# The opening of a two-layer attention and mixture-of-experts kernel: group-by-group normalization, router rows ahead of the first values, weight folds beside the expert choice

**Profile.** One profiled execution on the slowest core, in us unless ns is written; L12 is line 12 of the kernel. 1 busy time (PEld: TensorE's weight loads), 2 busy tenths in 40 slices (PEclk: granted clock), 3 DMA queues, 4 the chain that ended last, 5 costly groups with the idle time before them and its releaser, 6 DMA issues.

```text
span 1147.2 us, 16791 instructions
## 1 busy us (share of the span) xinstructions
PE 1033.6 (90%) x6152; PEld 886.9 (77%) x6152; DVE 692.5 (60%) x1494; ACT 528.7 (46%) x1095; POOL 405.5 (35%) x385
## 2 busy tenths in 40 slices
PE   3558899999999984788899999999999999999993
PEld 3347788888888863577788898988888888888882
DVE  7578777777777857688754644474766200137862
ACT  4424654555545536642344545445453233345641
POOL 1036544554455450000333322322231345432344
PEclk9779999999999997996999999999999999999997
DMA  9914335555565337525477655545234679889961
GB/s 302 275 51 147 92 102 175 161 163 176 159 199 187 121 100 246 171 85 234 117 276 289 245 192 188 193 178 199 106 129 185 217 266 341 322 317 335 394 269 65
DMA packets 120401, 228.65 MB, mean 199 GB/s; under 512 B 14938, under 2 KB 103914, under 8 KB 115328
## 3 DMA queue, kind: packets, MB, share of 16 engines
q1 hardware_dynamic: 106448, 189.31, 47.9%
q0 software_dynamic: 13872, 38.27, 10.2%
HBM read 166.98 MB, written 62.79 MB: 200 GB/s over the span
## 4 chain that ended last, share of the span: by engine, by line
PE 74%; DVE 12%; ACT 6%; DMA 3%; issue 2%; POOL 1%; SPq 1%; ACTq 0%; POOLq 0%; DVEq 0%
PE PS L1302 20%; PE PS L1312 20%; PE PS L1201 6%; PE PS L1086 4%; PE PS L1036 4%; PE PS L1140 3%; PE PS L1095 2%; PE PS L1167 2%; PE PS L1211 2%; PE PS L1178 2%; PE PS L1153 2%; PE PS L1277 1%; PE PS L1288 1%; DVE KB L1478 1%; ACT XN L2182 1%
## 5 line engine op out<-in xcount | busy, mean ns | idle before, releaser
L1302 PE MATMUL PS<-xgT,WE 128*128 128x256 f32 (+1 forms) x1248 | 256.2, 363 | 4.3 <-ACT hT L2251 3.6
L2251 ACT ACTIVATE hT<-PS,WE 128x256 f32<-128x256 f32 (+1 forms) x312 | 140.2, 454 | 237.0 <-PE PS L1302 233.9
L1302 PEld LDWEIGHTS PS<-xgT,WE 128*128 128x128 f32 x1248 | 220.3, 191 | 33.1 <-ACT hT L2251 5.7
L1312 PE MATMUL PS<-WE,hT 128*128 128x256 f32 x1104 | 244.6, 379 | 0.0
L1312 PEld LDWEIGHTS PS<-WE,hT 128*128 128x128 f32 x1104 | 207.4, 190 | 27.0
L1905 DVE TENSOR_TENSOR y<-PS,WE 128x512 f32<-128x512 f32 (+1 forms) x38 | 24.3, 639 | 221.4 <-PE PS L1312 221.4
L2351 POOL DMA_INDIRECT xg<-xn_dram,token_of x71 | 74.6, 1051 | 144.4 <-DVE result_of L1821 119.5
L2363 POOL DMA_INDIRECT result<-y,result_of x53 | 53.7, 1013 | 179.1 <-DVE y L1905 172.1
L1036 PE MATMUL PS<-XT,Wf 128*128 128x256 f32 x384 | 95.7, 406 | 3.3 <-ACT Z L2029 3.3
L1036 PEld LDWEIGHTS PS<-XT,Wf 128*128 128x128 f32 x384 | 76.6, 205 | 15.8 <-ACT Z L2029 4.9
L2310 POOL TENSOR_TENSOR prob<-prob,row_sum 128x512 f32<-128x512 f32 x56 | 58.6, 1047 | 60.6 <-DVE row_sum L1516 60.3
(11 more groups left out here) (276 smaller groups left out, 1719.0 us busy)
## 6 DMA issues: line engine op xcount, KB each, us to landing
WE<-in_experts SPq DMA_DIRECT2D x39, 2180.0 KB, 9.4
wgu<-in_w_gate SPq DMA_DIRECT2D x32, 256.0 KB, 2.8
wgu<-in_w_up SPq DMA_DIRECT2D x32, 256.0 KB, 3.1
wdn<-in_w_down SPq DMA_DIRECT2D x32, 256.0 KB, 3.8
result<-zeros SPq DMA_DIRECT2D x16, 512.0 KB, 4.9
xs<-late_dram SPq DMA_DIRECT2D x16, 512.0 KB, 12.7
both<-result SPq DMA_DIRECT2D x16, 512.0 KB, 9.6
table<-zeros POOLq DMA_DIRECT2D x1, 5160.0 KB, 33.1
```

The source lines that it names most:

```text
L1302: m = e.matmul(PS[:, FIRST_H_BANK + nth % HR, 0:rows], W1[n % WR][:, k, c * P:(c + 1) * P], xgT[:, n % 2, k, 0:rows], start=k == 0, stop=k ...
L1312: m = e.matmul(PS[:, u.bank, j * D:(j + 1) * D], hT[:, n % 2, c, j * P:(j + 1) * P], W2[n % WR][:, c, :], start=c == 0, stop=c == KF - 1)
L2251: e.activation(hT[:, n % 2, c, 0:rows], PS[:, FIRST_H_BANK + (KF * n + c) % HR, 0:rows], ACT.Gelu_apprx_tanh, bias=b1[n % WR][:, c:c + 1], ...
```

**Timings so far.**

| what | before |
| --- | --- |
| time, median of 3 runs | 1152.22 us (1151.48 to 1152.24) |
| the profiled execution's own time; its span | 1149.36 us; 1147.2 us |
| TensorE busy | 1033.6 us, 90% of the span |
| VectorE busy | 692.5 us, 60% |
| ScalarE busy | 528.7 us, 46% |
| GpSimd busy | 405.5 us, 35% |
| mean granted TensorE clock | 0.959 |
| eight statistics of a group on VectorE | 10.45 to 14.77 us |
| load of `bn` (`in_attn_b`), the last of those behind `dft_in` | issued at 16.53 us, 6.6 us to landing |
| normalization of the third and fourth group on VectorE | 28.20 to 31.83 us |

**Task.**

```python
def reference(...):
    x = L0_attn_x                       # (4, 1024, 256)
    xn = _layernorm(x)
    s = _L0_attn_ref(xn, ...)           # 16 heads, windows of 64 tokens: qkv, softmax(q k + bias) v, projection
    g = _silu(_L0_ffn_ref(xn, ...))     # router with 32 experts, best one, at most 160 tokens each
    x = x + s * g
    xn = _layernorm(x)
    s = _L1_attn_ref(xn, ...)           # x @ Wq, Wk, Wv, then Fourier transforms of the 256 values
    g = _silu(_L1_ffn_ref(xn, ...))     # 8 experts, best two
    return x + s * g

def _L0_ffn_ref(x, w_router, w_gate, w_up, w_down):
    ...
    logits = xt @ w_router
    probs = softmax(logits)
    top1 = argmax(probs)
    pos = cumsum(one_hot(top1))[arange(T), top1] - 1
    slot = where(pos < C, top1 * C + pos, E * C)
    ...
```

**Modification.**

`start()` normalizes each group of tiles right after its own statistics and no longer two groups later. The logits of the first groups stand ahead of the first queries, and those of the last group ahead of the wait for the first keys. The folds stand between `route0_center` and `route0_count` and no longer in the steps, and `fold_bias_terms` stands behind `q_bias`, ahead of the third group's statistics. No operation is added or removed.

```diff
     def start():
         add("stats", 0, 0)
-        add("stats", 0, 8)
         add("norm", 0, 0)
         turn(0, 0)
+        add("stats", 0, 8)
+        add("norm", 0, 8)
+        turn(0, 8)
+        logits0(0)
+        add("q_bias")
+        add("fold_bias_terms")
         add("stats", 0, 16)
-        add("norm", 0, 8)
-        add("q_bias")
+        add("norm", 0, 16)
+        turn(0, 16)
+        logit_turn(0)
+        logits0(8)
         q(0)
+        add("route0_reset")
+        add("stats", 0, 24)
+        add("norm", 0, 24)
         k(0, LATER)
-        turn(0, 8)
-        add("stats", 0, 24)
-        add("norm", 0, 16)
-        add("norm", 0, 24)
-        add("route0_reset")
-        logits0(0)
-        turn(0, 16)
-        logits0(8)
-        logit_turn(0)
         v(0, LATER)
         turn(0, 24)
         logit_turn(8)
         logits0(16)
+        logits0(24)
         need(("k_out", 0))
-        logits0(24)
         need(("v_out", 0))
         logit_turn(16)
         logit_turn(24)
@@
         add("route0_best")
         add("route0_hot")
         add("route0_center")
+        for n in range(3):
+            for c in range(KD):
+                fold(n, c)
         route0_count()
@@
     def routing():
         fold_v_bias()
         yield
-        for n in range(3):
-            for c in range(KD):
-                fold(n, c)
-                yield
-            if n == 1:
-                add("fold_bias_terms")
         fold_biases()
         yield
```

**After the run.** The edit cost 0.58% of the run time.

The changed kernel takes 1158.86 us (median of six runs, 1157.69 to 1160.12) against 1151.85 us for the kernel before, measured beside it (1147.17 to 1154.32). The ratio is 1.0058, with a 95% interval of 1.0043 to 1.0074: slower by some 6.7 us. The profiled execution took 1158.92 us, its span is 1156.8 us.

A forecast was written before the change was run, and what follows sets the result against it. The prediction took a chain of handovers to bound the first 70 us, with shifts reaching the end. Opening +2 us, folds +3 us and 1.5 us given back made +3.5 us, or 1155.7 us, range 1149.5 to 1160.

The forecast's parts named there:

- What bounds the kernel there: First 70 us: a chain of handovers binds, TensorE is full only later, so a shift reaches the end unless absorbed.
- The opening: From start to choice: last normalization near 41 us instead of 32, choice near 52 us instead of 49.98, +2 us.
- The other waits that it named: Opening: VectorE waits for the load landing at 23.1 us; last logits take the keys' bank, their turn the values'.
- The folds ahead of the count: Between choice and count: fifth fold waits for an eviction behind the exponential; count 4.4 us later, scatters 3 us later.
- What the steps give back: First steps lose six folds, at most 6.2 us of TensorE; VectorE and later scatters limit the return to 1.5 us.
- The sum: Whole kernel: 2 + 3 - 1.5 = +3.5 us, or 1155.7 us.
- The strongest way to the other side: Opening gains 2 us, TensorE binds the first steps, nearly all fold time returns: 4 us, 1148 us; faster by over 0.2%: 0.23.

**Why the prediction was right in its direction and named half of the loss.**

The cause of the outcome is the order of two items in queues that run in order. Each makes an engine on the critical chain wait for one that is not ready. `logit_turn(0)`, which now stands ahead of the last group's statistics, holds VectorE until TensorE has transposed (turned) the first logits: 2.92 us. `route0_center`, which stands ahead of the folds, puts ScalarE's exponential ahead of the evictions that free their banks, so TensorE's fifth fold waits for it, and the count starts 6.26 us behind the end of the scan, VectorE's running count that it needs. With `logit_turn(0)` put behind the last normalization, `route0_center` behind the folds, and all else of the change kept, the kernel took 0.9985 of the time before (0.9968 to 1.0001) instead of 1.0058 (1.0043 to 1.0074).

- **What bounds the kernel there: right.** The prediction said that a chain of handovers sets the first 70 us and that a shift of it reaches the end. With the new opening alone, the choice was 3.5 us late, the first scatter 3.5 us and the first product of the experts, which stands at 143.7 us in the kernel before, 3.6 us; the time was 1.0053 of that before.
- **The opening: mechanism right, size too small.** The prediction had the last normalization near 41 us, the choice near 52 us and a loss of 2 us. In the changed kernel VectorE sat idle for 2.92 us until TensorE had turned the first logits (32.46 us), and the last normalization ended at 40.84 us, as forecast. The other waits that it named are there too, and small: VectorE's for the load of the bias terms (0.97 us, until 22.64 us), TensorE's for ScalarE's evictions of the first keys (2.28 us) and values (1.39 us). But the choice started at 54.73 us, 4.75 us late. The term that was mis-sized is the way from the last normalization to the choice, 13.9 us instead of 11: from 40 to 50 us the granted clock was 0.62, from 50 to 60 us 0.53, near the lower level of 0.50, and each of the two sets of router products on this way took 1.93 us. With `logit_turn(0)` put behind the last normalization, and the folds in the steps, they took 1.07 us each, at 0.92 from 38 to 48 us, and the same way 11.4 us, so they alone are 1.7 of the 2.5 us between the two. The choice started at 48.91 us and the kernel took 0.9988 of the time before.
- **The folds ahead of the count: mechanism right, size too small.** The prediction had the fifth fold wait for the first one's eviction, that wait for the exponential, and the count start 4.4 us late, 3 us after what a warmer clock gives back. By its own terms (61.64 + 0.37 + 2 x 1.03 against 59.48 us) that is 4.6 us, and 3.6 us with the 1 us given back, so a part of the miss is arithmetic. The count started 6.26 us behind the scan. Centring, exponential and eviction took 2.67 us (64.22 to 66.89), close to the 2.6 us forecast. The two folds after them took 3.59 us (66.89 to 70.48), not 2 x 1.03 us: that price came from a row of the steps, with a granted clock of 0.83 from 70 to 80 us; here TensorE had been idle for 5.44 us, and from 66.5 to 70.5 us the clock was 0.50. The count itself took 4.93 us (70.48 to 75.41) instead of 5.75 us (59.48 to 65.23), so the clock gave back 0.8 us and the term was 5.4 us, not 3. With the folds in this place but the opening of before, the kernel took 1.0041 of the time before (1.0022 to 1.0060). The Trainium skill says in "TensorE: Matmul & The Clock Gate", section "Architectural detail: the array is 16× 32×32, not 1× 128×128", that the queues of ScalarE and VectorE are strictly first in, first out; the trace agrees: four evictions whose products were ready stood from 61.4 us on behind an exponential that began at 65.37 us.
- **What the steps give back: the size met by luck, the reason half right.** The prediction counted 1.5 us for the steps without the folds; in the changed kernel it was 1.2 us (10.2 us late at the first scatter, 9.0 us at the first expert product). Other orders with the folds out of the steps don't repeat it: with the old opening the delay grew by 2.4 us there, with both items moved a lead of 1.2 us shrank to 0.7 us. The prediction named VectorE and the scatters as what keeps the rest. VectorE is right: on the chain of work that ended last, from the first scatter to the first expert product, TensorE has 37.7 us and VectorE 23.0 us in the kernel before, 26.7 and 35.7 us in the changed kernel. GpSimd, which runs the scatters, is not on it in either. The clock, which the prediction left out of this step, has a part too: with the folds ahead of the count, the kernel with the old opening and the one with both items moved go through the same operations on that way, with the same 33.2 us of VectorE, but 33.4 and 31.5 us of TensorE; from 82 to 127 us they were granted 0.81 and 0.88. The kernel before had 0.94 there. The Trainium skill states in "TensorE: Matmul & The Clock Gate", section "What's actually happening", that the default state is the throttled one and activity releases it. The rows of this stretch agree in the main: TensorE was busy for 39.8 us of it in the kernel before, for 32.9 and 35.0 us in these two.
- **The sum.** 2 + 3 - 1.5 = +3.5 us was forecast. The trace of the changed kernel has 4.75 + 5.4 - 1.2 = +9.0 us at the first expert product, and the times say +6.7 us (0.58% of 1151.85 us). Part of the gap is that the kernel before was profiled in an execution 2 to 3 us faster than its median. The strongest way to the other side, an opening that gains 2 us and folds whose time comes back, didn't happen: even with the folds in idle time and the count on time, the kernel gained only 0.15%, with an interval that touches 1.

What stays open: the opening alone (1.0053) and the folds alone (1.0041) add up to 1.0094 by the times, and the whole change measures 1.0058. The marks in the traces add up better (3.6 + 6.5 = 10.1 us against 9.0 us at the first expert product). The kernel before itself ran from 1146.5 to 1155.0 us, and part of the rest lies within these intervals.

**What to carry to other kernels.**

Where one list of items feeds several engines in order, read each item for every engine that takes part in it: an item moved for one engine's sake can place another engine's long wait ahead of work that a third one needs. Filling idle time with N products needs N free banks, or evictions that stand ahead of anything that waits; with four banks and six products the fill itself became the wait. And price TensorE work at the clock of the place that it moves to: here a fold cost 1.8 us behind 5.44 us of idle time, and 0.87 to 1.03 us in the steps. Before work is taken off an engine, see what stands next on the chain: here VectorE took TensorE's place, and the 5 us of folds bought nothing.

**What the hardware showed that was not expected.**

- A fold (two calls of 257 columns, f32) took 0.87 us at full clock (in the chain of the kernel before, at 91.51 us), and two folds behind 5.44 us of idle time took 3.59 us together, 1.8 us each, at a granted clock of 0.50.
- Taking some 5 us of work off TensorE in a stretch where it then waits for VectorE went with a lower granted clock there. With the same mended opening it was 0.94 from 82 to 127 us with the folds in the steps and 0.88 without; with the old opening 0.94 and 0.81. Each is one execution.
- The same opening starts the choice at different times in different executions: 48.15, 49.53 and 49.98 us with the old order, 53.49, 54.73 and 55.41 us with the new one (in the run with 49.53 us the bias terms stand earlier, ahead of the choice; all other differences of order lie behind it). The granted clocks of these stretches differ too. The effect of the order, 5.3 us between the means, stands clear of that; effects of 1 us would not.
